# First stage of a four-block image kernel: variances from shifted squares on ScalarE, small loads issued by SyncE, half of the padded copy made during the load

## The chip, the cores and the metric

The kernel runs on one core of a Trainium2 chip. The metric is device time of one execution, in microseconds (us), as the median of several runs. The profile is one further execution, recorded with the hardware profiler.

## The reference, cut to what matters

The input is one float32 image `x` of 256 channels and 112 x 112 pixels. Four blocks follow one another, each on a group norm (32 groups of 8 channels) of the running image, and each added to it. The change lies in the first two.

```python
def _gn(v, G=32, eps=1e-05):
    g = v.reshape(B_, G, C_ // G, H_, W_)
    m = jnp.mean(g, axis=(2, 3, 4), keepdims=True)
    s = jnp.var(g, axis=(2, 3, 4), keepdims=True)
    return ((g - m) / jnp.sqrt(s + eps)).reshape(v.shape)

# _L0_conv_ref: 7x7 window means, one norm over all of them, channel attention, a gate per channel
y = x.reshape(b, c, h_, WIN, w_, WIN).mean(axis=(3, 5))
...
gate = jax.nn.sigmoid(out.mean(axis=-1).reshape(b, c, 1, 1))
return gate * x

# _L1_conv_ref: per channel, two neighbouring max pools of sizes 1, 3, ..., 13, mixed by a score
gap = jnp.mean(x, axis=(2, 3))
hmid = jax.nn.relu(jnp.einsum('bc,ec->be', gap, w1) + b1)
score = jnp.einsum('be,ce->bc', hmid, w2) + b2
...
return frac_b * b_out + frac_s * s_out + x

x = x + _L0_conv_ref(_gn(x), ...)
x = x + _L1_conv_ref(_gn(x), ...)
x = x + _L2_conv_ref(_gn(x), ...)   # token projections, a scan over tokens, a projection back
x = x + _L3_conv_ref(_gn(x), ...)   # a 4x4 filter
```

The first block needs, for each channel, the mean and variance of its 12544 pixels and the sums of its 256 windows of 7 x 7. Everything about the gate, the score and the pool sizes is then arithmetic on 128 x 2 numbers (128 partitions, and two channel tiles of 128 channels each), with the averages over groups done by TensorE. So the whole image must have been read before the first pool can start.

## The kernel before, in words

The image stays in SBUF as `x[128, 2, 12544]`: two channel tiles, one channel on each partition. `program` calls six stages one after the other, each a `Block` of hand-written instruction streams for the five engines, with a barrier of all engines between blocks. Order within an engine is the order of the code; order between engines comes from semaphores.

`load_and_gate` is the first stage. SyncE (SP) issues the image as eight DMAs of 28 rows each, four for each channel tile (L178), and each has its own semaphore. ScalarE (ACT) issues eleven small loads from its own queue: the constants, six vectors of 256 numbers (gamma, beta, wq, wk, wv, b2, L189), the 16 numbers of b1 (L190), the two halves of `w1` transposed (L192), and `w2` transposed (L194). All of these raise one semaphore, `small_loaded`, for which TensorE (PE), ACT and VectorE (DVE) wait before the first group norm. As each image load arrives, DVE runs seven `bn_stats` over 448 pixels each (L259) and four window sums of 7 rows each (L263). When the last is done, two `bn_aggr` (L267) give mean and variance for each channel, a copy (L269) puts them where PE reads them, and a long chain of small steps that goes between DVE, PE and ACT follows: group norm (L92 to L113), the norm over windows, queries and keys, the attention softmax, the gate, the second group norm, the score, and the limits of the pools (L361). In that chain ACT takes square roots (L99), copies transposed queries and keys (`qT`, `kT`, L200 and L201), and evaluates exponentials and a sigmoid.

`max_pools` works on two padded buffers, `pool0` and `pool1` (117 lines of 116 numbers). For each channel tile, GpSimd (POOL) sets the borders of both (L400 to L402), ACT copies the image into one (L409), and DVE waits for both, then applies twelve passes of a shifted maximum over the whole image (L424) and six more passes (L429 to L434). Meanwhile ACT rescales the image in place (L411).

The scalar streams of the two stages, which the change edits most:

Of the kernel before, what the change touches and what calls it, by code (L numbers as in the profile page):

```python
# [115 lines left out]
def load_and_gate(nc, k, a, sem):  # L116

    with ExitStack() as ctx:
# [6 lines left out]
        x, small = k.x, k.small  # L125
        bst = sb("bst", [P, CT, N // BN, 6])
        agg = sb("agg", [P, CT, 2])
        stats = sb("stats0", [P, 2 * CT])
        stats1 = sb("stats1", [P, 2 * CT])
# [26 lines left out]
        x_loaded = [sem(f"x_loaded{i}") for i in range(CT * LOADS)]  # L156
        small_loaded = sem("small_loaded")
        eps_set = sem("eps_set")
        gn = k.norm
# [11 lines left out]
        with nc.Block() as block:  # L171
            @block.sync
            def _(sp):
                xs = a.x.rearrange("a (t p) (l r) w -> (a t) p l (r w)", p=P, r=LOAD_ROWS)
                for t in range(CT):
                    for i in range(LOADS):
                        lo = i * LOAD_ROWS * W
                        sp.dma_start(x[:, t, lo:lo + LOAD_ROWS * W], xs[t, :, i, :]).then_inc(x_loaded[t * LOADS + i], 16)  # L178

            @block.gpsimd  # L180
            def _(pool):
                nc.gpsimd.memset(eps[:], GN_EPS).then_inc(eps_set, 1)

            @block.scalar
            def _(act):

                act.dma_start(k.const[:], a.const).then_inc(small_loaded, 16)
                for dst, src in smalls:
                    act.dma_start(dst[:], src.rearrange("(t p) -> p t", p=P), allow_slow_non_contiguous=True).then_inc(small_loaded, 16)  # L189
                act.dma_start(b1[:], a.l1_b1.rearrange("(e o) -> e o", o=1)).then_inc(small_loaded, 16)  # L190
                for t in range(CT):
                    act.dma_start(w1T[:, t, :], a.l1_w1[:, t * P:(t + 1) * P].rearrange("e p -> p e"),  # L192
                                  allow_slow_non_contiguous=True).then_inc(small_loaded, 16)
                act.dma_start(w2T[:], a.l1_w2.rearrange("c e -> e c"), allow_slow_non_contiguous=True).then_inc(small_loaded, 16)  # L194
                act.wait_ge(small_loaded, n_small + 16)
                act.wait_ge(eps_set, 1)
                group_norm_act(nc, act, gn, X_NORM, chan["var"][:], chan["std"][:], eps[:])
                group_norm_act(nc, act, gn, WINDOW_NORM, tot["var"][:], tot["std"][:], eps[:])
                act.wait_ge(qk_T, 1)
                nc.scalar.copy(qT[:].rearrange("p a b -> p (a b)"), psQ[:])  # L200
# [49 lines left out]
            def _(dve):  # L250
# [3 lines left out]
                for t in range(CT):  # L254
                    for i in range(LOADS):
                        dve.wait_ge(x_loaded[t * LOADS + i], 16)
                        for j in range(LOAD_ROWS * W // BN):
                            n = i * (LOAD_ROWS * W // BN) + j
                            nc.vector.bn_stats(bst[:, t, n, :], x[:, t, n * BN:(n + 1) * BN])  # L259
                        for j in range(LOAD_ROWS // WIN):  # L260
# [4 lines left out]
                step(last)  # L265
                for t in range(CT):
                    step(nc.vector.bn_aggr(agg[:, t, :], bst[:, t, :, :]))  # L267

# [93 lines left out]


def max_pools(nc, k, sem):

# [4 lines left out]
    with ExitStack() as ctx:  # L370
        bufs = [ctx.enter_context(nc.sbuf_tensor(f"pool{i}", [P, LINES, PITCH], F32)) for i in range(2)]
        cleared, copied, based, dve_step = sem("pool_cleared"), sem("pool_copied"), sem("pool_based"), sem("dve_step_pool")
# [20 lines left out]
        with nc.Block() as block:  # L393
            @block.gpsimd
            def _(pool):
                for t in range(CT):
                    if t > 0:
                        pool.wait_ge(dve_step, t * per_tile - 1)
                    for b in bufs:
                        nc.gpsimd.memset(b[:, 0:BEFORE, :], -FMAX)  # L400
                        nc.gpsimd.memset(b[:, BEFORE + H:, :], -FMAX)
                        nc.gpsimd.memset(b[:, BEFORE:BEFORE + H, W:], -FMAX).then_inc(cleared, 1)  # L402

            @block.scalar
            def _(act):
                for t in range(CT):
                    if t > 0:
                        act.wait_ge(dve_step, t * per_tile - 1)
                    nc.scalar.copy(at(t), image(t)).then_inc(copied, 1)  # L409
                    act.wait_ge(copied, t + 1)  # L410
                    nc.scalar.activation(x[:, t, :], x[:, t, :], ACT.Identity, scale=small["c0"][:, t:t + 1],  # L411
                                         bias=small["d"][:, t:t + 1]).then_inc(based, 1)

            @block.vector
            def _(dve):
                step = Steps(dve, dve_step)
                for t in range(CT):
                    b = t
                    dve.wait_ge(cleared, 2 * (t + 1))
                    dve.wait_ge(copied, t + 1)  # L420
                    for rows in (False, True):
# [1290 lines left out]
def program(nc, a):  # L1712

    with ExitStack() as ctx:
# [27 lines left out]

        k.norm = NormSignals(sem)
        load_and_gate(nc, k, a, sem)
        max_pools(nc, k, sem)
        k.bn = sb("block_stats", [P, CT, N // BN, 6])
# [24 lines left out]
```

## Time and profile before

| | |
|---|---|
| median of three runs | 3235.26 us (3231.20 to 3238.64) |
| the profiled execution | 3236.11 us |
| its span, first to last instruction | 3234.3 us |
| mean granted TensorE clock, whole span | 0.712 of full speed |
| DVE busy | 2751.5 us (85% of the span) |
| PE busy | 2192.6 us (68%) |
| ACT busy | 1331.9 us (41%) |
| POOL busy | 1108.9 us (34%) |

The share of busy time is an average over six stages with different limits. The image load and gate take the first 104 us, the pools go on to 597 us, and the projections, the scan over tokens, the projection back and the filter fill the rest. The change touches only the first two, so it is read by stretches of these, in microseconds from the start of the span.

### The profile page before, as it was taken

Reading aid. Unit: us, or ns where it says so; the run is one execution under the profiler, and the core shown is the slowest. Engines: PE = TensorE matmul, PEld = TensorE weight load, DVE = VectorE, ACT = ScalarE, POOL = GpSimd, SP = SyncE. Lnnn points to the kernel's source line nnn. Section 1 sums busy time; section 2 is a strip of 40 time slices with the busy share of each in tenths; the row PEclk is TensorE's granted clock in tenths of the full one; section 3 lists DMA queues with packets and bytes.
Section 4 is the critical chain, followed back from the end, with each engine's and each line's share of the span. In section 5 each row is a group of like instructions: output and inputs, shape, how many; then the busy total and the mean of one; then the engine's idle time right before and its main releaser. Section 6 shows DMA issues by size and latency. Waiting matters only on the chain. (4 is left out here: it accounts for less than half of the span.)

```text
span 3234.3 us, 127310 instructions
## 1 busy us (share of the span) xinstructions
PE 2192.6 (68%) x49112; PEld 1617.7 (50%) x49112; DVE 2751.5 (85%) x10608; ACT 1331.9 (41%) x4829; POOL 1108.9 (34%) x1329
## 2 busy tenths in 40 slices
PE   0000000277777759999999999999999999656689
PEld 0000000144444447777776776777777677423379
DVE  8799999888888868888888888888888888699966
ACT  0300200045555535555455555555555555334355
POOL 0000000068888843333333333333333333244300
PEclk9999999999999965555555555555555555566789
DMA  4000000123333322222222222222222222223212
GB/s 164 0 0 0 0 0 0 53 102 133 133 133 132 129 82 46 46 46 43 46 46 46 46 45 46 43 46 46 46 46 46 45 46 46 72 96 109 68 64 102
DMA packets 379976, 197.15 MB, mean 61 GB/s; under 512 B 260016, under 2 KB 349368, under 8 KB 378296
## 3 DMA queue, kind: packets, MB, share of 16 engines
q1 hardware_dynamic: 369400, 189.38, 20.6%
q8 instruction: 369, 6.05, 0.8%
q10 hardware_dynamic: 10048, 0.43, 0.2%
q14 instruction: 159, 1.30, 0.1%
HBM read 98.14 MB, written 91.52 MB: 59 GB/s over the span
## 5 line engine op out<-in xcount | busy, mean ns | idle before, releaser
L1009 POOL TENSOR_TENSOR scan_lhs<-scan_raw_sb,scan_pair_mask 128x128 f32<-128x128 f32 x392 | 170.4, 455 | 1015.6 <-ACT scan_raw_sb L1048 1015.6
L1071 ACT ACTIVATE scan_sc_root<-scan_st 128x1 f32<-128x1 f32 x784 | 159.0, 203 | 624.2 <-DVE scan_st L1275 619.9
L1149 PE MATMUL scan_z_ps<-scan_grad,scan_lhs_scaled 32*32 32x32 f32 x6264 | 301.9, 246 | 117.6 <-DVE scan_grad L1292 96.2
L1001 POOL TENSOR_SCALAR scan_kq_blocks<-scan_kq_compact,constants 128x256 f32<-128x256 f32 x392 | 356.6, 926 | 9.4 <-DMA scan_kq_compact<-dram_kq_features 9.4
L728 PE MATMUL ps_qk<-constants,proj_w_nat 128*128 128x128 f32 x8 | 2.2, 434 | 510.0 <-DMA proj_b_row<-in_ttt_b_dram 510.0
L1155 PE MATMUL scan_w_ps<-scan_grad,scan_lhs_scaled 32*64 32x32 f32 x6264 | 341.8, 300 | 0.0
L424 DVE SCALAR_TENSOR_TENSOR pool<-pool,limits 128x12768 f32<-128x12768 f32 (+2 forms) x24 | 322.1, 13421 | 12.5 <-ACT pool L409 11.7
L1081 ACT ACTIVATE scan_lhs_scaled<-scan_lhs,scan_sc_rq 128x128 f32<-128x128 f32 x784 | 315.1, 402 | 16.6 <-DVE scan_sc_rq L1280 8.2
L1149 PEld LDWEIGHTS scan_z_ps<-scan_grad,scan_lhs_scaled 32*32 32x32 f32 x6264 | 190.9, 140 | 250.2 <-DVE scan_grad L1292 239.1
L1273 DVE CUSTOM_DVE_ANT_0 scan_sc_y<-scan_z_ps,scan_g_lr 128x32 f32<-128x32 f32 x784 | 149.9, 191 | 174.2 <-PE scan_z_ps L1149 155.9
L1155 PEld LDWEIGHTS scan_w_ps<-scan_grad,scan_lhs_scaled 32*64 32x64 f32 x6264 | 237.2, 199 | 50.2
L1144 PE MATMUL scan_zbar_ps<-scan_w_state,scan_kq_blocks 64*32 64x32 f32 x6272 | 260.1, 248 | 0.7 <-DVE scan_grad L1292 0.7
L1162 PE MATMUL scan_zbar_ps<-scan_grad,scan_lhs_scaled 32*32 32x32 f32 x6272 | 257.5, 246 | 0.0
L728 PEld LDWEIGHTS ps_qk<-constants,proj_w_nat 128*128 128x128 f32 x8 | 1.4, 216 | 510.1 <-DMA proj_b_row<-in_ttt_b_dram 510.0
L1137 PE MATMUL scan_z_ps<-scan_w_state,scan_kq_blocks 64*32 64x32 f32 x6272 | 252.8, 243 | 0.1
L1124 PE MATMUL scan_zbar_ps<-scan_grad_sum,constants 32*32 32x128 f32 x1568 | 248.3, 415 | 0.0
L1292 DVE SCALAR_TENSOR_TENSOR scan_grad<-scan_sc_zc,scan_sc_e,scan_sc_m 128x32 f32<-128x32 f32 x784 | 220.9, 282 | 29.0 <-DVE scan_sc_e L1288 1.1
L1120 PE MATMUL scan_z_ps<-scan_grad_sum,constants 32*32 32x32 f32 x6272 | 242.3, 236 | 0.0
L1285 DVE SCALAR_TENSOR_TENSOR scan_sc_m<-scan_rows,scan_sc_root,scan_sc_yc 128x32 f32<-128x32 f32 x784 | 221.3, 282 | 1.7 <-ACT scan_sc_root L1071 1.4
L1288 DVE CUSTOM_DVE_ANT_0 scan_sc_junk<-scan_z_ps,scan_sc_m,scan_sc_rq 128x32 f32<-128x32 f32 x784 | 196.7, 251 | 28.1
L1082 ACT ACTIVATE scan_sc_rate<-scan_last_rate,scan_sc_rq 128x1 f32<-128x1 f32 x784 | 219.2, 280 | 0.0
L1300 DVE SCALAR_TENSOR_TENSOR scan_grad_sum<-scan_grad,scan_sc_rate,scan_grad_sum 128x32 f32<-128x32 f32 x735 | 188.2, 256 | 27.1 <-DVE scan_grad L1292 1.0
(283 smaller groups left out, 5717.9 us busy)
## 6 DMA issues: line engine op xcount, KB each, us to landing
dram_scan_rows<-proj_row SPq DMA_DIRECT2D x98, 272.0 KB, 2.1
scan_rows<-dram_scan_rows SPq DMA_DIRECT2D x784, 34.0 KB, 2.0
dram_kq_features<-proj_kqT SPq DMA_DIRECT2D x98, 256.0 KB, 2.1
scan_kq_compact<-dram_kq_features SPq DMA_DIRECT2D x196, 128.0 KB, 2.4
image<-in_x_dram SPq DMA_DIRECT2D x8, 1568.0 KB, 19.9
dram_q_tokens<-proj_qk_rotated SPq DMA_DIRECT2D x98, 128.0 KB, 1.7
dram_scan_outputs<-scan_zbar SPq DMA_DIRECT2D x784, 16.0 KB, 1.6
fin_z<-dram_scan_outputs SPq DMA_DIRECT2D x14, 896.0 KB, 5.0
```

The costliest lines, as they stand in the source:

```text
L424: step(nc.vector.scalar_tensor_tensor(out=at(1 - b, 0, 0, r, c), in0=at(b, o, 0, r, c) if rows else at(b, 0, o, r, c), scalar=k.limits[:, ...
L1001: nc.gpsimd.tensor_scalar(kqE[:, p, :, :, j // 2, j % 2, :], kqc[:, j // 2, :, p * CH:(p + 1) * CH, :], k.chan_head[:, j % 2:j % 2 + 1], N ...
L1081: nc.scalar.activation(lhs_s[:, n % 2, :], lhs[:, p, n, :], ACT.Copy, scale=rq[:]).then_inc(lhs_ready, 1)
L1120: nc.tensor.matmul(out[rows_of(r)], k.pair_ones[rows_of(r)], gsum[rows_of(r), w, :], start=True, stop=False)
L1124: return nc.tensor.matmul(zb_ps[half][rows_of(r), first * HD:(first + n) * HD], k.pair_ones[rows_of(r)], gsum[rows_of(r), at:at + n, :].re ...
L1137: last = nc.tensor.matmul(out[rows_of(r)], kqE[half, p, r // 2, n, 0].rearrange("p h t -> p (h t)"), wsb[half, w, r // 2, :], start=False, ...
L1144: nc.tensor.matmul(zbar(n)[rows_of(r)], kqE[half, p, r // 2, n, 1].rearrange("p h t -> p (h t)"), wsb[half, w, r // 2, :], start=(n % HALF ...
L1149: last = nc.tensor.matmul(out[rows_of(r)], pairs[rows_of(r)], grads[rows_of(r)], start=False, stop=True)
L1155: last = nc.tensor.matmul(w_ps[half, r // 2 * 512:r // 2 * 512 + HD], lhs_s[rows_of(r), n % 2, 2 * PW:], grad[rows_of(r), n % 2, :], start ...
L1162: last = nc.tensor.matmul(zbar(n)[rows_of(r)], lhs_s[rows_of(r), n % 2, PW:2 * PW], grad[rows_of(r), n % 2, :], start=False, stop=False, s ...
L1285: nc.vector.scalar_tensor_tensor(out=m[:], in0=u, scalar=root[:], in1=yc[:], op0=ALU.mult, op1=ALU.add).then_inc(m_ready, 1)
L1292: nc.vector.scalar_tensor_tensor(out=grad[:, n % 2, :], in0=zc[:], scalar=e[:], in1=m[:], op0=ALU.mult, op1=ALU.subtract).then_inc(grad_re ...
```

## The change

Six edits go together.

- DVE no longer runs `bn_stats` over the image. For each channel tile it takes `bn_stats` of the first 448 pixels only, and their negated mean becomes a `shift` for each channel.
- ACT squares `x + shift` over each load as it arrives, with the sum of the squares in `square_sums` (eight activations of 128 x 3136).
- The mean now comes from the window sums that DVE computes anyway, and the variance from the sum of squares less the squared distance of mean and shift.
- Five of the small loads (six DMAs: b1, both halves of w1, w2, wv, b2) are issued by SP after the image loads, and no longer by ACT.
- `pool0` is allocated around both stages as `k.padded`. POOL sets its borders in the first stage, and ACT copies the first channel tile into it in four pieces of 28 rows: two between the squares of the second tile, two behind the square root of the window norm.
- In `max_pools`, POOL sets only the borders of `pool1` for the first tile, and ACT's copy and DVE's wait for it are left out for that tile.

```diff
-        bst = sb("bst", [P, CT, N // BN, 6])
+        bst = sb("bst", [P, CT, 6])
...
+        squares = sb("squares", [P, LOAD_ROWS * W])
+        sqsum = sb("square_sums", [P, CT, LOADS])
...
             def _(sp):
...
+                sp.dma_start(b1[:], a.l1_b1.rearrange("(e o) -> e o", o=1)).then_inc(small_loaded, 16)
+                for t in range(CT):
+                    sp.dma_start(w1T[:, t, :], a.l1_w1[:, t * P:(t + 1) * P].rearrange("e p -> p e"),
+                                 allow_slow_non_contiguous=True).then_inc(small_loaded, 16)
+                sp.dma_start(w2T[:], a.l1_w2.rearrange("c e -> e c"), allow_slow_non_contiguous=True).then_inc(small_loaded, 16)
+                for dst, src in smalls[-2:]:
+                    sp.dma_start(dst[:], src.rearrange("(t p) -> p t", p=P), allow_slow_non_contiguous=True).then_inc(small_loaded, 16)
             def _(pool):
                 nc.gpsimd.memset(eps[:], GN_EPS).then_inc(eps_set, 1)
+                borders(nc, k.padded)
             def _(act):
+                def padded(i):
+                    rows = slice(BEFORE + i * LOAD_ROWS, BEFORE + (i + 1) * LOAD_ROWS)
+                    nc.scalar.copy(k.padded[:, rows, 0:W], x[:, 0, i * LOAD_ROWS * W:(i + 1) * LOAD_ROWS * W].rearrange("p (r c) -> p r c", c=W))
...
-                for dst, src in smalls:
+                for dst, src in smalls[:-2]:
...
+                for t in range(CT):
+                    act.wait_ge(shift_ready, t + 1)
+                    for i in range(LOADS):
+                        act.wait_ge(x_loaded[t * LOADS + i], 16)
+                        if t or i:
+                            act.wait_ge(squares_done, t * LOADS + i)
+                        nc.scalar.activation(squares[:], x[:, t, i * LOAD_ROWS * W:(i + 1) * LOAD_ROWS * W], ACT.Square,
+                                             bias=shift[:, t:t + 1], accum_out=sqsum[:, t, i:i + 1]).then_inc(squares_done, 1)
+                        if t == 1 and i < 2:
+                            padded(i)
                 act.wait_ge(small_loaded, n_small + 16)
...
                 group_norm_act(nc, act, gn, WINDOW_NORM, tot["var"][:], tot["std"][:], eps[:])
+                for i in range(2, LOADS):
+                    padded(i)
                 act.wait_ge(qk_T, 1)
...
                         dve.wait_ge(x_loaded[t * LOADS + i], 16)
-                        for j in range(LOAD_ROWS * W // BN):
-                            n = i * (LOAD_ROWS * W // BN) + j
-                            nc.vector.bn_stats(bst[:, t, n, :], x[:, t, n * BN:(n + 1) * BN])
+                        if i == 0:
+                            step(nc.vector.bn_stats(bst[:, t, :], x[:, t, 0:BN]))
+                            step(nc.vector.bn_aggr(agg[:, t, :], bst[:, t, :]))
+                            nc.vector.tensor_scalar(shift[:, t:t + 1], agg[:, t, 0:1], -1.0, None, ALU.mult).then_inc(shift_ready, 1)
...
                 step(last)
-                for t in range(CT):
-                    step(nc.vector.bn_aggr(agg[:, t, :], bst[:, t, :, :]))
+                step(nc.vector.tensor_reduce(out=agg[:, :, 0:1].rearrange("p t o -> p (t o)"), in_=ysum[:], op=ALU.add, axis=AX.X))
+                step(nc.vector.tensor_scalar(agg[:, :, 0:1], agg[:, :, 0:1], 1.0 / N, None, ALU.mult))
+                step(nc.vector.tensor_tensor(off[:], agg[:, :, 0:1].rearrange("p t o -> p (t o)"), shift[:], ALU.add))
+                step(nc.vector.tensor_tensor(off[:], off[:], off[:], ALU.mult))
+                dve.wait_ge(squares_done, CT * LOADS)
+                step(nc.vector.tensor_reduce(out=agg[:, :, 1:2].rearrange("p t o -> p (t o)"), in_=sqsum[:], op=ALU.add, axis=AX.X))
...
+def borders(nc, buf):
+    nc.gpsimd.memset(buf[:, 0:BEFORE, :], -FMAX)
+    nc.gpsimd.memset(buf[:, BEFORE + H:, :], -FMAX)
+    return nc.gpsimd.memset(buf[:, BEFORE:BEFORE + H, W:], -FMAX)
...
-                    for b in bufs:
-                        nc.gpsimd.memset(b[:, 0:BEFORE, :], -FMAX)
...
+                    for b in bufs[1:] if t == 0 else bufs:
+                        borders(nc, b).then_inc(cleared, 1)
...
-                    nc.scalar.copy(at(t), image(t)).then_inc(copied, 1)
-                    act.wait_ge(copied, t + 1)
+                        nc.scalar.copy(at(t), image(t)).then_inc(copied, 1)
+                        act.wait_ge(copied, t)
...
-                    dve.wait_ge(cleared, 2 * (t + 1))
-                    dve.wait_ge(copied, t + 1)
+                    dve.wait_ge(cleared, 2 * t + 1)
+                    if t > 0:
+                        dve.wait_ge(copied, t)
...
+        with nc.sbuf_tensor("pool0", [P, LINES, PITCH], F32) as k.padded:
+            load_and_gate(nc, k, a, sem)
+            max_pools(nc, k, sem)
```

On ACT the head of the first stage moves. Before, `ch_b` is the vector b2, `b` the 16 numbers of b1, and the table load stands ahead of the first square root:

```order
L189 DMA ch_wk<-in_wk_dram 128x2x1
L189 DMA ch_wv<-in_wv_dram 128x2x1
L189 DMA ch_b<-in_l_b_dram 128x2x1
L190 DMA b<-in_l_b_dram 16x1
L192 DMA w1T<-in_l_w_dram 128x16x1 x2
L194 DMA w2T<-in_l_w_dram 16x256x1
L99 ACT_TABLE_LOAD
L99 ACTIVATE ch_std<-ch_var,eps 128x2
L99 ACTIVATE tot_std<-tot_var,eps 128x1
L200 COPY qT<-ps_1 128x512
```

Now, with `pool` the padded buffer `k.padded`:

```order
L205 DMA ch_wk<-in_wk_dram 128x2x1
L212 ACT_TABLE_LOAD
L212 ACTIVATE squares,square_sums<-image,shift 128x3136 x5
L201 COPY pool<-image 128x28x112
L212 ACTIVATE squares,square_sums<-image,shift 128x3136
L201 COPY pool<-image 128x28x112
L212 ACTIVATE squares,square_sums<-image,shift 128x3136 x2
L99 ACT_TABLE_LOAD
L99 ACTIVATE ch_std<-ch_var,eps 128x2
L99 ACTIVATE tot_std<-tot_var,eps 128x1
L201 COPY pool<-image 128x28x112 x2
L223 COPY qT<-ps_1 128x512
```

Six DMA issues have left ACT's stream, and eight squares, one table load and four copies have come in; a table load still stands ahead of the first square root.

On DVE the same stage now reads as follows (before, each of the eight loads had seven BN_STATS and four TENSOR_REDUCE, with two BN_AGGR at the end):

```order
L281 BN_STATS bst<-image 128x6
L282 BN_AGGR agg<-bst 128x2
L283 TENSOR_SCALAR shift<-agg 128x1
L287 TENSOR_REDUCE ysum<-image 128x16 x16
L290 TENSOR_REDUCE agg<-ysum 128x2
L291 TENSOR_SCALAR agg<-agg 128x2
L292 TENSOR_TENSOR mean_off_shift<-agg,shift 128x2
L293 TENSOR_TENSOR mean_off_shift<-mean_off_shift 128x2
L295 TENSOR_REDUCE agg<-square_sums 128x2
L296 SCALAR_TENSOR_TENSOR agg<-agg,mean_off_shift 128x2
L300 COPY stats<-agg 128x2x2
```

The first four rows come twice, once for each channel tile; the window sums (L287, before L263) are as many as before, and the seven rows at the end take the place of the two BN_AGGR and the copy.

## Rows read from the trace of the kernel before

**Rows 1.** Busy by stretch: length, PE, PEld, DVE, ACT, POOL; clock, DMA share, GB/s.

```profile
8.10:36.90 28.80, 0.00 (x0) 0.00 (x0) 28.77 (x45) 0.00 (x0) 0.00 (x0) 1.00 1.01 378
36.90:67.90 31.00, 0.00 (x0) 0.00 (x0) 30.82 (x48) 0.00 (x0) 0.00 (x0) 1.00 0.11 1
104.10:114.80 10.70, 0.00 (x0) 0.00 (x0) 0.00 (x0) 10.67 (x2) 2.00 (x6) 1.00 0.00 1
```

**Rows 2.** Timeline of DVE while the image arrives: start us, duration us, operation.

```profile
8.12 3.79 DVE L259 BATCH_NORM_STATS2 bst<-image 128x6 f32<-128x448 f32 x7 [8.12 <-DMA image<-in_x_dram]
...
62.14 3.58 DVE L263 TENSOR_REDUCE ysum<-image 128x16 f32<-128x784 f32 x4
65.75 1.86 DVE L267 BATCH_NORM_AGGREGATE agg<-bst 128x2 f32<-128x168 f32 x2
67.65 0.17 DVE L269 COPY stats<-agg 128x4 f32<-128x4 f32 x1
```

**Rows 3.** DMAs of the first stage: issues, then us from issue to landing.

```profile
L178 SPq DMA_DIRECT2D image<-in_x_dram x8: 403/479/653, 0.7 to 4.4; - x8
...
DMA to landing us min/median/max: 7.4/19.9/32.5
...
image<-in_x_dram SPq DMA_DIRECT2D x1, 1568.0 KB, 21.5
...
ch_wk<-in_wk_dram ACTq DMA_DIRECT2D x1, 1.0 KB, 33.2
...
w2T<-in_l_w_dram ACTq DMA_DIRECT2D x1, 16.0 KB, 6.3
```

**Rows 4.** Timeline of the chain that follows the statistics.

```profile
67.97 0.56 PE L92 MATMUL ps<-stats,constants 128*128 128x4 f32 x2 [67.97 <-DVE stats L269]
...
70.34 1.28 ACT L99 ACT_TABLE_LOAD   x1 [70.34 <-DVE ch_var L111]
...
80.59 0.69 DVE L297 TENSOR_REDUCE ch_vbar<-y 128x2 f32<-128x512 f32 x1
...
83.33 0.59 ACT L200 COPY qT<-ps 128x512 f32<-128x512 f32 x1 [6.10 <-PE ps L226]
...
88.28 0.19 ACT L204 ACTIVATION_READ_ACCUMULATOR ex<-sm,ch_nmx 128x1 f32 x1
```

**Rows 5.** Timeline from the last limits to the first pool pass.

```profile
103.02 0.17 DVE L361 TENSOR_SCALAR limits<-limits 128x12 f32<-128x12 f32 x1
...
104.10 10.64 ACT L409 COPY pool<-image 128x12544 f32<-128x12544 f32 x1 [6.49 <-PEq L171]
...
104.64 0.48 POOL L402 MEMSET pool<- 128x448 f32 x1
...
114.86 148.13 DVE L424 SCALAR_TENSOR_TENSOR pool<-pool,limits 128x12656 f32<-128x12656 f32 x11 [11.68 <-ACT pool L409]
```

**Rows 6.** Timeline at the end of the pools and the start of the next stage.

```profile
583.86 13.28 DVE L434 SCALAR_TENSOR_TENSOR image<-pool,coef_cb,image 128x12544 f32<-128x12544 f32 x1
597.63 0.39 SPq L618 DMA_DIRECT2D proj_w_nat<-in_q_w_dram  x1
...
607.11 1.11 PE L728 MATMUL ps_qk<-constants,proj_w_nat 128*128 128x128 f32 x4 [509.96 <-DMA proj_b_row<-in_ttt_b_dram]
```

**Rows 7.** Single lines: durations in ns (min/median/max), first and last start in us.

```profile
L709 ACT ACTIVATE proj_sq<-image,coef_gb,coef_ga x196: 477/478/481, 644.3 to 1136.8; 128x128 f32 x184, 128x128 f32<-128x128 f32 x12
...
L411 ACT ACTIVATE image<-image,coef_d,coef_c x2: 10842/10842/10843, 114.8 to 353.4; 128x12544 f32<-128x12544 f32 x2
...
L409 ACT COPY pool<-image x2: 10645/10647/10649, 104.1 to 342.7; 128x12544 f32<-128x12544 f32 x2
...
L259 DVE BATCH_NORM_STATS2 bst<-image x56: 606/608/627, 8.1 to 61.6; 128x6 f32<-128x448 f32 x56
```

**Rows 8.** Timeline of ACT's own queue: DMA issues, start us and duration us.

```profile
5.07 7.12 ACTq L189 DMA_DIRECT2D ch_b<-in_l_b_dram  x1
...
36.65 1.26 ACTq L194 DMA_DIRECT2D w2T<-in_l_w_dram  x1
```

More of the change, by code:

```diff
@@ L125, in load_and_gate @@
         x, small = k.x, k.small
-        bst = sb("bst", [P, CT, N // BN, 6])
+        bst = sb("bst", [P, CT, 6])
         agg = sb("agg", [P, CT, 2])
+        shift = sb("shift", [P, CT])
+        off = sb("mean_off_shift", [P, CT])
+        squares = sb("squares", [P, LOAD_ROWS * W])
+        sqsum = sb("square_sums", [P, CT, LOADS])
         stats = sb("stats0", [P, 2 * CT])
@@ L157, in load_and_gate @@
         small_loaded = sem("small_loaded")
+        shift_ready, squares_done = sem("shift_ready"), sem("squares_done")
         eps_set = sem("eps_set")
@@ L182, in _ @@
                 nc.gpsimd.memset(eps[:], GN_EPS).then_inc(eps_set, 1)
+                borders(nc, k.padded)
             @block.scalar
             def _(act):
+                def padded(i):
+                    rows = slice(BEFORE + i * LOAD_ROWS, BEFORE + (i + 1) * LOAD_ROWS)
+                    nc.scalar.copy(k.padded[:, rows, 0:W], x[:, 0, i * LOAD_ROWS * W:(i + 1) * LOAD_ROWS * W].rearrange("p (r c) -> p r c", c=W))
                 act.dma_start(k.const[:], a.const).then_inc(small_loaded, 16)
-                for dst, src in smalls:
+                for dst, src in smalls[:-2]:
                     act.dma_start(dst[:], src.rearrange("(t p) -> p t", p=P), allow_slow_non_contiguous=True).then_inc(small_loaded, 16)
-                act.dma_start(b1[:], a.l1_b1.rearrange("(e o) -> e o", o=1)).then_inc(small_loaded, 16)
                 for t in range(CT):
-                    act.dma_start(w1T[:, t, :], a.l1_w1[:, t * P:(t + 1) * P].rearrange("e p -> p e"),
-                                  allow_slow_non_contiguous=True).then_inc(small_loaded, 16)
-                act.dma_start(w2T[:], a.l1_w2.rearrange("c e -> e c"), allow_slow_non_contiguous=True).then_inc(small_loaded, 16)
+                    act.wait_ge(shift_ready, t + 1)
[7 more added lines that the diff above has]
+                            padded(i)
                 act.wait_ge(small_loaded, n_small + 16)
@@ L265, in _ @@
                 step(last)
-                for t in range(CT):
-                    step(nc.vector.bn_aggr(agg[:, t, :], bst[:, t, :, :]))
+                step(nc.vector.tensor_reduce(out=agg[:, :, 0:1].rearrange("p t o -> p (t o)"), in_=ysum[:], op=ALU.add, axis=AX.X))
[4 more added lines that the diff above has]
+                step(nc.vector.tensor_reduce(out=agg[:, :, 1:2].rearrange("p t o -> p (t o)"), in_=sqsum[:], op=ALU.add, axis=AX.X))
+                step(nc.vector.scalar_tensor_tensor(out=agg[:, :, 1:2].rearrange("p t o -> p (t o)"),
+                                                    in0=agg[:, :, 1:2].rearrange("p t o -> p (t o)"), scalar=1.0 / N, in1=off[:],
+                                                    op0=ALU.mult, op1=ALU.subtract))
                 nc.vector.tensor_copy(stats[:].rearrange("p (s t) -> p t s", t=CT), agg[:]).then_inc(gn.stats, 1)
@@ L361, in _ @@
                 step(nc.vector.tensor_scalar(lim[:], lim[:], FMAX, None, ALU.mult))
+def borders(nc, buf):
+    nc.gpsimd.memset(buf[:, 0:BEFORE, :], -FMAX)
+    nc.gpsimd.memset(buf[:, BEFORE + H:, :], -FMAX)
+    return nc.gpsimd.memset(buf[:, BEFORE:BEFORE + H, W:], -FMAX)
 def max_pools(nc, k, sem):
     with ExitStack() as ctx:
-        bufs = [ctx.enter_context(nc.sbuf_tensor(f"pool{i}", [P, LINES, PITCH], F32)) for i in range(2)]
+        bufs = [k.padded, ctx.enter_context(nc.sbuf_tensor("pool1", [P, LINES, PITCH], F32))]
         cleared, copied, based, dve_step = sem("pool_cleared"), sem("pool_copied"), sem("pool_based"), sem("dve_step_pool")
@@ L398, in _ @@
                         pool.wait_ge(dve_step, t * per_tile - 1)
-                    for b in bufs:
-                        nc.gpsimd.memset(b[:, 0:BEFORE, :], -FMAX)
-                        nc.gpsimd.memset(b[:, BEFORE + H:, :], -FMAX)
-                        nc.gpsimd.memset(b[:, BEFORE:BEFORE + H, W:], -FMAX).then_inc(cleared, 1)
+                    for b in bufs[1:] if t == 0 else bufs:
+                        borders(nc, b).then_inc(cleared, 1)
             @block.scalar
@@ L1743, in program @@
         k.norm = NormSignals(sem)
-        load_and_gate(nc, k, a, sem)
-        max_pools(nc, k, sem)
+        with nc.sbuf_tensor("pool0", [P, LINES, PITCH], F32) as k.padded:
+            load_and_gate(nc, k, a, sem)
+            max_pools(nc, k, sem)
         k.bn = sb("block_stats", [P, CT, N // BN, 6])
```

## The prediction

> **What bounds the kernel now.** I read busy time by stretch first. While the image arrives, from 8.1 to 36.9 us, the DMA engines are full (share 1.01, 378 GB/s) and DVE is busy for 28.77 of 28.80 us; then for another 31 us DVE is busy for 30.82 us, the DMAs are nearly idle (0.11), and PE and ACT do nothing at all [rows 1]. So the load ends at about half of the stage and DVE alone sets the rest. The timeline says with what: on each of eight loads, seven `bn_stats` and four window sums (3.79 and 3.58 us as merged rows), the last window sum ending at 65.72 us, then 1.86 us of `bn_aggr` and a copy [rows 2]. The last image DMA is issued at about 4.4 us and lands 32.5 us later, at 36.9 us; the first of the second tile, issued at about 2.9 us, lands 21.5 us later, at 24.4 us [rows 3]. PE can start the group norm only at 67.97 us [rows 4].
>
> From there a serial chain of small steps runs to the limits (end 103.19 us), and then the next stage starts with an exposed copy: ACT pads the image for 10.64 us and DVE's first pool pass waits 11.68 us, to 114.86 us [rows 5]. In that stretch DVE has nothing [rows 1]. Behind it DVE's pool passes are back to back to 597.14 us, and the next stage's first load is issued only at 597.63 us, after the barrier, and PE waited until then for it and its companions [rows 6]. So nothing behind the pools can have started early, and each microsecond won or lost ahead of them moves the end by one microsecond.
>
> **The change, part by part.** DVE's share of a load falls from 11 instructions to four window sums, 3.58 us, below the load's own pace: from 24.4 to 36.9 us are three loads, 4.2 us each. So DVE follows the DMAs and ends its sums 3.58 us after the last landing, at 36.9 + 3.6 = 40.5 us. `bn_stats` took 606 to 627 ns whether the DMAs ran or not [rows 7], so I charge nothing for reading while data arrives. On the first load of each tile come the shift's three steps: one `bn_stats` of 0.61 us and two small ones that I price like the copy of 0.17 us [rows 2] with a gap, 1.0 us in all. Then come a reduction of 512 elements (like L297, 0.69 us [rows 4]) and three small steps of 0.2 us: 41.8 us.
>
> ACT is the other arm. A square of 3136 elements is not in the trace, but its shape is bracketed by L709 (128 elements, a Square, 0.478 us) and L411 (12544, 10.842 us) [rows 7]: (10.842 - 0.478)/12416 = 0.835 ns for an element, so 0.478 + 3008 x 0.000835 = 2.99 us. With the accumulator's read, 0.19 us [rows 4], that overlaps it a little, I take 3.1 us, as each square also waits for the one before. A copy of 28 rows is a quarter of L409 with a little fixed cost, between 2.66 and 2.8 us; I take 2.7. ACT keeps up with the first tile (3.1 against 4 us). On the second it starts at 24.4 + 1.0 = 25.4 us and does four squares and two copies in one piece: 25.4 + 4 x 3.1 + 2 x 2.7 = 43.2 us. That is later than DVE's 41.8, so **the squares end the stage**; DVE adds a reduction, one step and the copy (0.65 us), PE starts at 44.0 us. The table load for Square, like that of L99 1.28 us [rows 4], fits between the first landing and the first shift. At best, were the squares free, DVE and the small loads would give 43.0 us.
>
> The Trainium skill's "ScalarE: Activation LUTs" (What ACT_TABLE_LOAD costs) gives 280 ns + 0.833 ns an element for an activation with a pointer bias, an estimate of 2.89 us for this square. By that the late tile would end 0.4 us earlier, and the sum would be larger by as much.
>
> The **small loads** now queue on SP behind the image. ACT is thereby free at about 3.7 us; before, its issues were stuck until 37.9 us [rows 8], which would have kept it from squaring at all. When do they land? Before, the last vector that stays on ACT, wk, was issued at 3.1 us and landed at 36.3; w2, issued last, landed at 36.65 + 6.3 = 42.95 [rows 3, 8]. What landed in these 6.65 us are the six DMAs that the change moves, 8720 elements (256 + 256 + 16 + 2 x 2048 + 4096). I let the same tail follow the last image load: 36.9 + 6.65 = 43.6 us, just hidden by the squares. The lower bound is 42.95. The upper bound, each of the six landing only after the one before, at the 6.3 us of w2, is 36.9 + 37.8 = 74.7 us; I stay near the lower end because before these DMAs did flow together. Behind the small loads SP has nothing to do until the stage ends; PE, ACT and DVE all wait for them.
>
> The first part therefore moves PE's start from 67.97 to 44.0: **-23.9 us**. The two remaining table loads and all small steps stay.
>
> The **padded copy**: two pieces lie in the squares' arm and are counted there. The other two, 5.4 us, stand between the square root of the window norm and the copy of `qT`, where ACT waited 6.10 us for PE's transposes [rows 4]: hidden with 0.7 us to spare, and if that cover were gone they would cost at most 5.4. DVE's first pass then waits only for POOL's borders of `pool1`, which take as long as the first buffer's did: the third ends at 104.64 + 0.48 = 105.12, against 114.86 [rows 5]: **-9.7 us**. The borders of `pool0`, three memsets on a POOL that is idle while the image arrives, cost nothing: nobody reads them for 100 us. The rescaling of the image (L411) starts 10.6 us earlier in the stage beside the first pass, as it did before, and is needed twelve passes later. ACT's copy takes the same 10.645 to 10.649 us with DVE idle (first) and busy (second) [rows 7], so I price no quarrel between the two.
>
> The sum: -23.9 - 9.7 = -33.6 us. The profiled execution took 3236.1 us, 0.8 above the median of the runs; so 3202.5 by the profile, 3201.7 from the median. I say **3202 us**.
>
> **The rivals.**
> *The two late pieces of the copy don't fit.* If ACT reaches them later than I think, or PE's transposes end sooner, up to 5.4 us return, and the time is 3207. For it speaks the thin margin of 0.7 us; against it that all times there were measured, in the same order.
> *The small loads become the bound.* A landing between 44 and 74.7 us costs up to 30.7 us, so up to 3233. For it: they are single-element transfers and now start behind eight loads of 1568 KB. Against it: they already landed after the image, by 6 us.
> *Slower: the element loads crawl.* One vector of 256 elements once held ACT's queue for 7.12 us [rows 8]. If SP's queue issued at that pace throughout, 8720 elements are 34 such pieces, 242 us, and the group norm would start at 279 us: 235 us later than I say, 3437 us. It turns slower than before as soon as they land after 44.0 + 33.6 = 77.6 us. Against it: that pace held only while image data was flowing; w2's 4096 elements were issued in 1.26 us once it had ended [rows 8].
> *The change doesn't do what it says:* squares on ACT are no quicker than `bn_stats` on DVE, or slow DVE or the load beside them, so that the stage still ends near 68 us. Then only the 9.7 us of the copy are left: 3226 us. Against it: an idle ACT at 3.1 us a load stands against 3.79 us on a full DVE [rows 1, 2], and L259 and L409 are even in every company [rows 7]. The Trainium skill's "ScalarE: Activation LUTs" (Rules for kernel authors) sends additions and multiplications to VectorE and not to ScalarE, which speaks for this rival.
>
> **How the numbers follow.** The forecast, both gains within some 3 us: 0.78. The copy exposed: 0.08. Late small loads: 0.08, of which 0.03 leave less than 0.2% (6.5 us, about what a measurement of this kernel can tell from no change). Squares that don't pay: 0.03. Crawling loads: 0.03. The range 3196 to 3212 takes in the best case of the first stage (43.0 instead of 44.0, 1 us), a spread of the runs of some 4 us to either side, the exposed copy, and small loads as late as about 50 us; 0.16 lies outside. Faster 0.94, same 0.03, slower 0.03.
>
> **What would show it.** Right: the eight window-sum groups end near 40.5 us, each following its load; squares of about 3 us, the last ending near 43.2; PE's L92 starts near 44 us and is released by DVE's copy or a small load, within a microsecond of each other; the copy of `qT` is still released by PE; DVE's first pool pass starts about 2 us after the limits, released by POOL; from there on all stages keep their lengths. Wrong: L92 released by a DMA well after 44 us; squares over 3.5 us or window sums over 1 us each; `qT` released by nothing but ACT's own copies; a first pool pass that waits longer than the borders; or a later stage that changes its length by more than the 4 us by which runs differ.

## The result: 3189.4 us, a stage that the change does not touch became 10 us shorter

The changed kernel takes 3189.36 us (median of 4 runs, 3186.28 to 3191.62) against 3234.80 us of the kernel before: a ratio of 0.9861 (95% interval 0.9845 to 0.9876). That is faster, as forecast, but 12.6 us faster than the 3202 forecast and below the range. The profiled execution took 3189.16 us, its span 3187.4 us, 46.9 less than before. The trace splits these 46.9 us into three:

| stretch | before | after | difference | forecast |
|---|---|---|---|---|
| start to the first load of the next stage | 597.63 | 562.62 | -35.0 | -33.6 |
| projection stage, from POOL's memset of `proj_row` to that of `scan_grad_sum` | 564.0 | 553.7 | -10.3 | 0 |
| everything behind | 2072.6 | 2071.0 | -1.6 | 0 |

### The first stage went as forecast

Timeline of DVE and PE in the kernel after (columns as in [rows 2]; PEld is the weight load):

```profile
36.32 3.60 DVE L287 TENSOR_REDUCE ysum<-image 128x16 f32<-128x784 f32 x4 [0.41 <-DMA image<-in_x_dram]
...
42.83 0.16 DVE L295 TENSOR_REDUCE agg<-square_sums 128x2 f32<-128x8 f32 x1 [1.60 <-ACT squares L212]
...
43.22 0.17 DVE L300 COPY stats<-agg 128x4 f32<-128x4 f32 x1
...
43.51 0.50 PEld L92 LDWEIGHTS ps<-stats,constants 128*128 128x128 f32 x2 [43.51 <-DMA ch_b<-in_l_b_dram]
43.54 0.56 PE L92 MATMUL ps<-stats,constants 128*128 128x4 f32 x2 [43.54 <-DVE stats L300]
```

The last window sums start as their load lands, at 36.32 us, and end at 39.92; after a reduction and three small steps DVE waits 1.60 us for ACT's squares. Its copy is done at 43.39, and PE starts at 43.54 us instead of 67.97 [rows 4]: -24.4, forecast -23.9. The trace names the last small load (`ch_b`, which is b2) at PE's weight load, but that DMA was in by then. Its issue:

```profile
39.51 0.47 SPq L190 DMA_DIRECT2D ch_b<-in_l_b_dram  x1
```

Its size and its time from issue to landing:

```profile
ch_b<-in_l_b_dram SPq DMA_DIRECT2D x1, 1.0 KB, 3.3
```

It landed at 39.51 + 3.3 = 42.8 us, 0.6 ahead of the end of DVE's copy. So the squares end the stage, and the small loads are 0.6 us short of doing so.

ACT in the same kernel:

```profile
36.63 2.90 ACT L212 ACTIVATE squares<-image,shift 128x3136 f32<-128x3136 f32 x1
39.45 0.19 ACT L212 ACTIVATION_READ_ACCUMULATOR squares<-image,shift 128x1 f32 x1
39.72 2.91 ACT L212 ACTIVATE squares<-image,shift 128x3136 f32<-128x3136 f32 x1
42.54 0.19 ACT L212 ACTIVATION_READ_ACCUMULATOR squares<-image,shift 128x1 f32 x1
...
53.12 5.50 ACT L201 COPY pool<-image 128x3136 f32<-128x3136 f32 x2
59.33 0.59 ACT L223 COPY qT<-ps 128x512 f32<-128x512 f32 x1 [0.70 <-PE ps L249]
```

A square takes 2.91 us (forecast 2.99) and the next starts 3.09 us later. The two late pieces of the padded copy are over at 58.6 us, and the copy of `qT` is still released by PE, with 0.70 us of idle time where 6.10 were before [rows 4]. The cover held, with the margin forecast.

The start of the pools and of the next stage:

```profile
78.12 0.17 DVE L392 TENSOR_SCALAR limits<-limits 128x12 f32<-128x12 f32 x1
...
79.36 0.48 POOL L398 MEMSET pool<- 128x448 f32 x1
79.87 13.40 DVE L460 SCALAR_TENSOR_TENSOR pool<-pool,limits 128x12656 f32<-128x12656 f32 x1 [1.58 <-POOL pool L398]
...
562.62 0.37 SPq L654 DMA_DIRECT2D proj_w_nat<-in_q_w_dram  x1
```

The first pool pass waits 1.58 us for POOL's borders and no longer 11.68 us for ACT [rows 5]. Its start moved by 114.86 - 79.87 = 34.99 us, and the next stage's first load by 597.63 - 562.62 = 35.01 us [rows 6]. So between these two places nothing was lost or won.

### The projection stage did not keep its length

Busy time by stretch (columns as in [rows 1]) over that stage, first of the kernel before, then of the one after:

```profile
597.70:1161.70 564.00, 378.55 (x1618) 251.31 (x1618) 491.30 (x1157) 264.17 (x696) 405.68 (x397) 0.97 0.34 124
```

```profile
562.70:1116.40 553.70, 376.82 (x1618) 250.73 (x1618) 491.19 (x1157) 264.40 (x696) 395.17 (x397) 0.95 0.34 127
```

The instructions are as many on every engine, and DVE and ACT are busy as long to within 0.3 us. Only POOL is busy for 10.5 us less, about what the stage is shorter. The granted clock of TensorE did not rise (0.97, 0.95), so it is no faster PE. By lines, POOL's difference is in one instruction: the power of -1/2 that turns a variance into 1/standard deviation (`proj_st`, 128 x 1; line 658 before, line 694 after), once for each of 98 token tiles. What the trace says of that line, before:

```profile
L658 POOL TENSOR_TENSOR proj_st<-proj_st,proj_minus_half x98: 552/680/787, 652.3 to 1147.5; 128x1 f32<-128x1 f32 x98
...
who waited for it (us, times):
  DVE proj_qk L838: 43.8, 98
```

and after:

```profile
L694 POOL TENSOR_TENSOR proj_st<-proj_st,proj_minus_half x98: 549/660/681, 618.0 to 1102.4; 128x1 f32<-128x1 f32 x98
...
who waited for it (us, times):
  DVE proj_qk L874: 23.5, 52
```

(Durations in ns, min/median/max, then first and last start.) Before, DVE waited for it in every tile, after in 52 of 98. Two neighbouring tiles in the timeline show what differs. Before:

```profile
805.03 0.43 DVE L818 TENSOR_TENSOR proj_u<-proj_qk_rotated,proj_g_row 128x256 f32<-128x256 f32 x1
805.08 0.79 POOL L658 TENSOR_TENSOR proj_st<-proj_st,proj_minus_half 128x1 f32<-128x1 f32 x1 [0.28 <-DVE proj_st L813]
...
810.08 0.43 DVE L818 TENSOR_TENSOR proj_u<-proj_qk_rotated,proj_g_row 128x256 f32<-128x256 f32 x1
810.23 0.68 POOL L658 TENSOR_TENSOR proj_st<-proj_st,proj_minus_half 128x1 f32<-128x1 f32 x1 [0.28 <-DVE proj_st L813]
```

After:

```profile
807.64 0.55 POOL L694 TENSOR_TENSOR proj_st<-proj_st,proj_minus_half 128x1 f32<-128x1 f32 x1 [0.28 <-DVE proj_st L849]
807.70 0.42 DVE L854 TENSOR_TENSOR proj_u<-proj_qk_rotated,proj_g_row 128x256 f32<-128x256 f32 x1
...
812.41 0.42 DVE L854 TENSOR_TENSOR proj_u<-proj_qk_rotated,proj_g_row 128x256 f32<-128x256 f32 x1
812.56 0.68 POOL L694 TENSOR_TENSOR proj_st<-proj_st,proj_minus_half 128x1 f32<-128x1 f32 x1 [0.28 <-DVE proj_st L849]
```

DVE's next instruction behind the variance, the scaled keys (`proj_u`, two operands of 256 elements), starts either just ahead of POOL's power or just behind it. Where the keys start 0.05 us ahead, the power takes 0.79 us; 0.15 us ahead, 0.68; 0.06 us behind, 0.55. In both held cases it ends some 0.4 us after the keys end (805.03 + 0.43 = 805.46, the power's end 805.87; 810.51 and 810.91). Put side by side for all 98 tiles, 96 powers before start behind the keys and end 0.39 to 0.42 us after them; the other two have no keys near and take 0.55 to 0.57 us. After, the keys come behind the power in every second tile, 46 of 98. The loop takes two tiles in one pass, so this is one of the two copies of the keys in the loop. Its start moved by 0.1 us, and the tile's time from 5.15 us (805.08 to 810.23) to 4.92 us (807.64 to 812.56). 46 times 0.23 us are 10.6 us.

The Trainium skill's "SBUF — State Buffer" (Who interferes with whom) has a rule for this pair: a VectorE instruction with two inputs in SBUF and a GpSimd instruction that reads SBUF contend, and the one that comes second waits. The trace agrees where the keys come first; the 0.4 us by which the power then outlasts the keys are less than the 0.55 us that it takes alone, so it is not held as a whole. In the other order the trace does not agree, and the measurement decides: the keys, 0.05 us or more behind the power, keep their 0.42 us. The longest keys seen behind a power took 0.45 us, in one tile each of e4 and e8 below, where they started 0.01 us after it.

So the open question was why the keys of one parity start 0.1 us later in a stage whose code the change leaves alone.

### The profile page after: what moved, and what is told of

It is laid out like the page before. It is cut to its first block and busy times, and to the rows that moved or that the text cites. A ratio compares the mean times of both kernels' runs of the same rounds, so it can differ in the third digit from the quotient of the medians.

```text
span 3187.4 us, 127292 instructions
## 1 busy us (share of the span) xinstructions
PE 2188.0 (69%) x49112; PEld 1615.4 (51%) x49112; DVE 2727.1 (86%) x10562; ACT 1358.3 (43%) x4849; POOL 1101.6 (35%) x1329
## 5 line engine op out<-in xcount | busy, mean ns | idle before, releaser
L1328 DVE SCALAR_TENSOR_TENSOR scan_grad<-scan_sc_zc,scan_sc_e,scan_sc_m 128x32 f32<-128x32 f32 x784 | 212.8, 271 | 28.8 <-DVE scan_sc_e L1324 0.9
```

## The experiments

"The stage" is the projection stage, from memset to memset as in the table. The experiments ran in three groups, each on another chip, and the kernel before, run beside each, took 3237.18 us (e1 to e4), 3239.21 us (e5 to e8) and 3235.48 us (e9 and e10). So totals of different groups are compared by their ratio to the kernel before, and what a change is worth is read from the traces.

The theories after the result were: **place**, that the 46 instructions fewer on DVE put the loop at another place of DVE's program (counted there, 316 instructions ahead of the loop, 362 before), and that its issue depends on the place; **numbers**, that two more semaphores shift something; **timing**, that the earlier or later arrival of the engines sets their phase; and for the mechanism itself **start order**, that the power is long because the keys start ahead of it.

**e1: the change, with DVE's loop back at 362.** 92 waits that are already met become 46 instructions on DVE, behind the last step of the first stage.

```diff
+                for _ in range(92):
+                    dve.wait_ge(gate_ready, 1)
```

> The changed kernel plus 92 waits on DVE that are met already (46 instructions), at the end of the first stage, so that DVE's instructions of all later stages stand as far from the program's start as in the kernel before (the projection loop at instruction 362 instead of 316). Placement theory (the 12 us that I did not forecast come from where DVE's loop in the projection stage stands in its program): that stage, from POOL's memset of the rows to its memset of the scan's sums, goes back from 553.7 to 564.0 us, its odd pow from 0.55 to 0.79 us, and the time is 3189.4 + 10.3 + some 2 us for the waits = 3202 us. Rival (it comes from the squares, the copies, the loads or their timing): the stage stays at 553.7 us, and the time is 3189.4 + 2 = 3191.5 us.

Measured 3207.39 us (ratio to the kernel before 0.9908, 0.9892 to 0.9925). The waits cost 5.3 us themselves (`proj_row` memset at 568.0 instead of 562.7; I had allowed 2). The stage is back at 564.6 us, with the power at 554/681/787 ns. The place theory stands.

**e2: the kernel before, with 18 instructions more.** 36 such waits, the loop at 380, which is 64 further than 316.

```diff
+                for _ in range(36):
+                    dve.wait_ge(gate_ready, 1)
```

> The kernel before plus 36 such waits on DVE (18 instructions) at the end of the first stage: DVE's projection loop moves from instruction 362 to 380, which leaves the same remainder as the changed kernel's 316 for 64 and every smaller power of two. Placement theory: the projection stage falls from 564.0 to 553.7 us with nothing else changed, and the time is 3234.8 - 10.3 + 1 = 3225.5 us. Rival: 564.0 us for the stage, 3235.8 us in all.

Measured 3239.45 us, ratio 1.0004 (0.9995 to 1.0014), the stage 564.7 us. That the short stage returns every 64 instructions is refuted.

**e3: the kernel before, with the two semaphores of the change, unused.**

```diff
+        shift_ready, squares_done = sem("shift_ready"), sem("squares_done")
```

> The kernel before with two semaphores declared and never used in the first stage, as the changed kernel has two more, so that all later semaphores get other numbers. Numbers theory: the projection stage falls to 553.7 us, 3224.5 us in all. Placement theory: it stays at 564.0 us, 3234.8 us in all.

Measured 3235.97 us in one run, the stage 563.6 us. The numbers theory falls.

**e4: the change without the early copy.** The padded copy and its borders go back into the pools; the new statistics and the small loads on SP stay.

```diff
-                borders(nc, k.padded)
...
-                        if t == 1 and i < 2:
-                            padded(i)
...
-                for i in range(2, LOADS):
-                    padded(i)
...
-                    for b in bufs[1:] if t == 0 else bufs:
+                    for b in bufs:
...
+                    nc.scalar.copy(at(t), image(t)).then_inc(copied, 1)
+                    act.wait_ge(copied, t + 1)
...
-                    dve.wait_ge(cleared, 2 * t + 1)
+                    dve.wait_ge(cleared, 2 * (t + 1))
+                    dve.wait_ge(copied, t + 1)
```

> The changed kernel with the padded copy put back into the pools (ACT's whole copy and the borders of both buffers there, none in the first stage). By the prediction's sum PE's first norm matmul stays at 43.5 us and the first pool pass starts 9.7 us later, so 3189.4 + 9.7 = 3199 us, if the projection stage stays at 553.7 us. If ACT's two copies between the squares were what ends the first stage, PE starts up to 5.4 us earlier and the time is 3194 us or more. DVE's projection loop stands one instruction further (317); by the placement theory the stage may or may not change, by up to 10.3 us.

Measured 3212.45 us (ratio 0.9921, 0.9904 to 0.9938). Timeline:

```profile
42.58 0.50 PEld L92 LDWEIGHTS ps<-stats,constants 128*128 128x128 f32 x2 [42.58 <-DMA ch_b<-in_l_b_dram]
...
78.78 10.64 ACT L439 COPY pool<-image 128x12544 f32<-128x12544 f32 x1 [6.12 <-PEq L176]
...
89.54 13.40 DVE L454 SCALAR_TENSOR_TENSOR pool<-pool,limits 128x12656 f32<-128x12656 f32 x1 [11.28 <-ACT pool L439]
```

DVE waits 11.28 us ahead of the first pool pass, 9.70 more than the 1.58 of the changed kernel: forecast 9.7. Without the two pieces among the squares the statistics are ready at 41.50 us, and PE then starts at 42.58, 0.96 sooner, released by the small load b2: behind the squares the small loads are the next bound, about 1 us away. On balance the early copy is thus worth some 8.7 us. That the first pass starts 9.67 us later all the same (89.54 instead of 79.87) is chance: the eight matmuls of the attention scores took 2.05 us in this execution and 1.16 in that of the changed kernel. They took 2.08 in e6, whose first stage is the changed kernel's, and 1.16 in e5, whose first stage is that of the kernel before, so their length goes with the execution and not with the change. And the stage is long again (563.9 us): the loop now stands at 317, one further than in the change.

**e5 and e6: the keys started behind the power**, in the kernel before and in the changed one. The same two lines at the head of the keys' step, waits for the rotary table that was loaded long ago, delay only when the keys issue.

```diff
                 def scaled_keys(s, p, h):
+                    for _ in range(4):
+                        dve.wait_ge(rope_loaded, 16)
```

> The kernel before with four waits that are met already ahead of DVE's scaled keys (L818) in the projection loop, so that they start after POOL's pow and not before it. Start-order theory (pow takes 0.55 us where the scaled keys start after it, 0.68 to 0.79 us where they start before it): pow falls to about 0.55 us on every token tile, a tile takes 4.92 us instead of 5.05 and 5.15 in turn, and the projection stage falls from 564.0 to about 564.0 - 98 x 0.18 = 546 us, 3236 - 17 = 3219 us in all. Rival (the pow's length belongs to its buffer or to something else in the changed kernel; the start order only goes with it): pow keeps 0.68 and 0.79 us, the stage 564 us or a little more for the waits, 3236 us or more in all.

> The changed kernel with the same four waits. Start-order theory: both parities of the loop at 4.92 us, the projection stage falls from 553.7 to about 546 us, 3189.4 - 7 = 3182 us in all, below both kernels. Rival: the stage stays at 553.7 us or goes back to 564 us, 3189 to 3200 us.

e5 took 3220.64 us (ratio 0.9944, 0.9927 to 0.9960), with the stage at 547.8 us; e6 took **3184.96 us** (0.9834, 0.9818 to 0.9850), with the stage at 546.7 us. The power in e5, then in e6:

```profile
L658 POOL TENSOR_TENSOR proj_st<-proj_st,proj_minus_half x98: 547/548/806, 652.1 to 1130.5; 128x1 f32<-128x1 f32 x98
...
  DVE proj_qk L840: 2.3, 4
```

```profile
L694 POOL TENSOR_TENSOR proj_st<-proj_st,proj_minus_half x98: 547/548/806, 618.1 to 1096.5; 128x1 f32<-128x1 f32 x98
...
  DVE proj_qk L876: 2.3, 4
```

Its median is 548 ns in both, and DVE waits for it 4 times in 98. In the loop the keys start 0.04 to 0.12 us behind the power in both parities, and are as long as before (0.42 to 0.43 us). Start order is confirmed. With it in hand the place makes no difference: the loops of e5 and e6 stand at 362 and 316, and their stages differ by 1.1 us. e6 is the fastest version found. How far it lies under the changed kernel is less certain, as the two were not run side by side: the medians differ by 4.4 us, the ratios to the kernel before by 0.0027, some 9 us, and their intervals overlap. By the spans of the profiled runs (3183.2 and 3187.4) it is 4.2: its stage is 7.0 us shorter, starts 0.9 us later (563.6) by the matmuls named under e4, and the stages behind it took 1.9 us more, which no run here explains and which is within what runs differ by.

**e7: the change, 10 us later.** POOL clears full lines of `pool1` for the first tile and not only their ends, so that the pools and all behind them start later; no instruction is added or moved.

```diff
-def borders(nc, buf):
+def borders(nc, buf, col=W):
...
-    return nc.gpsimd.memset(buf[:, BEFORE:BEFORE + H, W:], -FMAX)
+    return nc.gpsimd.memset(buf[:, BEFORE:BEFORE + H, col:], -FMAX)
...
-                        borders(nc, b).then_inc(cleared, 1)
+                        borders(nc, b, 0 if t == 0 else W).then_inc(cleared, 1)
```

> The changed kernel with POOL's last border memset of the first channel tile made as wide as the line (112 x 116 elements instead of 112 x 4), so that the pools start some 10 us later and no instruction of any engine moves in its program. Placement theory: the projection stage stays at 553.7 us, and the time is 3189.4 plus the delay, some 3200 us. Timing theory (the stage's length hangs on when it starts): the stage goes back to 564 us, some 3210 us.

Measured 3199.23 us in one run; the stage starts 10.5 us later and is 553.5 us long, with the power at 547/660/679 ns. The timing theory falls.

**e8: the change, with one more instruction on DVE.** As e1, with 2 waits instead of 92: the loop at 317.

```diff
+                for _ in range(2):
+                    dve.wait_ge(gate_ready, 1)
```

> The changed kernel with two waits that are met already at the end of DVE's first stage: one instruction, some 0.1 us, and DVE's projection loop at instruction 317 instead of 316, with all other engines where the changed kernel has them. Placement theory (DVE's own place): the projection stage goes back to 564 us and odd pows to 0.79 us, 3199.7 us in all. If the place of ACT's, SP's or POOL's instructions or the squares' stage itself made the difference: 553.7 us, 3189.5 us.

Measured 3203.66 us in one run; the stage starts 0.2 us later than in the changed kernel (562.9 us) and is 564.4 us long, with the power at 548/679/786 ns. One instruction that waits for nothing, 500 us ahead of the loop, costs 10.7 us in it. Of the theories named, e7 and this leave only the place.

**e9: the change, with all small loads on ACT again.**

```diff
-                sp.dma_start(b1[:], a.l1_b1.rearrange("(e o) -> e o", o=1)).then_inc(small_loaded, 16)
...
-                for dst, src in smalls[:-2]:
+                for dst, src in smalls:
...
+                act.dma_start(b1[:], a.l1_b1.rearrange("(e o) -> e o", o=1)).then_inc(small_loaded, 16)
...
```

> The changed kernel with all small loads issued by ACT again, ahead of its squares. By the prediction ACT is then held until 37.9 us, eight squares of 3.1 us and two copies of 2.7 us end at 68.1 us, and PE's first norm matmul starts at about 68.8 us instead of 43.5: 25.3 us lost, some 3215 us in all. If ACT's queue were not held by its issues (the loads moved only for their landing), PE would start within 2 us of 43.5. DVE's projection loop stands at 316, as in the changed kernel, while ACT's (106) and SP's (46) stand elsewhere: by the placement theory with DVE's own place the projection stage stays at 553.7 us.

Measured 3213.81 us in one run. ACT and its queue:

```profile
35.98 1.41 ACTq L203 DMA_DIRECT2D w2T<-in_l_w_dram  x1
37.48 1.28 ACT L210 ACT_TABLE_LOAD   x1 [37.48 <-issue]
38.78 2.91 ACT L210 ACTIVATE squares<-image,shift 128x3136 f32<-128x3136 f32 x1
...
68.27 0.19 ACT L210 ACTIVATION_READ_ACCUMULATOR squares<-image,shift 128x1 f32 x1
```

Stuck in its issues to 37.4 us, ACT squares all eight loads after the image has landed; PE starts at 69.28 us (forecast 68.8), later than in the kernel before. So the new statistics win nothing while ACT issues the small loads ahead of its squares, as the prediction argued from [rows 8]. The projection stage, whose DVE program is the changed kernel's, stays short: 552.6 us.

**e10: the kernel before, with its loop at 444**, that is 128 further than 316, by 164 waits.

```diff
+                for _ in range(164):
+                    dve.wait_ge(gate_ready, 1)
```

> The kernel before with 164 met waits (82 instructions) on DVE at the end of the first stage, so that its projection loop stands at 444 = 316 + 128. If the place that matters recurs every 128 instructions (64 was ruled out), the projection stage falls from 564.0 to 553.7 us in a kernel that has nothing of the change, and the time is 3236 - 10.3 + some 9 for the waits = 3235 us. If not, 564 us for the stage, 3245 us in all.

```profile
L660 POOL TENSOR_TENSOR proj_st<-proj_st,proj_minus_half x98: 547/659/680, 659.9 to 1144.2; 128x1 f32<-128x1 f32 x98
```

Measured 3229.90 us in one run, beside 3235.48 of the kernel before. The waits delay the stage by 7.9 us, and yet the kernel is faster: the stage is 552.7 us long. The short stage thus appears in a kernel that holds nothing of the change. It was seen at 316 and 444, and not at 317, 362 and 380. The clock does not sort the runs: the clock granted to TensorE over the stage is 0.97 in the kernel before (long) and in e9 and e10 (short), and 0.95 in e2 (long) and in the changed kernel (short).

## Why the prediction was wrong

The terms of the sum held; the step that carried them to the end of the kernel did not.

- **What bounds the start, and the first part (-23.9): right.** PE moved by -24.4 us. (From 67.97 to the 44.0 forecast is 24.0 and not 23.9.) ACT began the second tile at 25.43 us, as forecast, and ended it at 42.73 instead of 43.2: a square holds ACT for 3.09 us where another square follows, and for 2.91 where a copy does, against 3.1 forecast for each. A square alone took 2.91 us, against 2.99 by interpolation between [rows 7]. The Trainium skill's "ScalarE: Activation LUTs" (What ACT_TABLE_LOAD costs), which gave 2.89 us as an estimate, was the nearer of the two; the measured 2.91 us decide.
- **The squares end the stage: right**, with the small loads 0.6 us behind, as e4 shows, too: with the squares' arm 1.9 us shorter (statistics at 41.50 instead of 43.39) PE starts only 0.96 us sooner, with the landing of b2.
- **The small loads must leave ACT: right** (e9).
- **The chain between: kept.** From PE's start to the end of the limits are 34.75 us, against 35.22. The 0.5 us to the good are luck: the eight matmuls named under e4 took 1.16 us in this execution and 2.08 in that of the kernel before, and another step lost 0.4.
- **The padded copy (-9.7): right** at the pools, 9.70 us in e4. In the pair of traces the time from the limits to the first pass fell by 11.67 - 1.58 = 10.1 us; the 0.4 beyond the copy come from POOL, which starts its borders 0.5 us after the limits instead of 0.9.
- **"From there on all stages keep their lengths": wrong.** The sum put everything behind the pools at nothing, on the premise that each microsecond ahead of the pools moves the end by one. The premise held as far as the next stage's first load (-34.99 became -35.01), and then the projection stage changed by -10.3 us. The argument looked only at who waits for whom across the barrier. It did not ask whether a loop behind the barrier runs the same when the instructions ahead of it in DVE's program are fewer, and the difference of two start times of 0.1 us in that loop decides over 10 us.
- **The rivals.** None of the four came. The cover over the late copies held with its 0.7 us; the small loads landed at 42.8 us, just under the lower bound of 42.95; the squares paid.

With the 35.0 us up to the next stage and the 10.3 us in it, 1.6 us of the 46.9 remain behind; the runs of one kernel differ by 5 us, so I read nothing into them. The forecast would have been 3200.3 by the measured size of its own terms (3235.3 - 35.0): inside its range.

What stays open is why the place of the loop delays the keys of one parity. The experiments fix that it is the count of DVE's instructions ahead of the loop (e7 and e8, with e3 and e10), and that the delay works through the start order (e5, e6); they do not show what in the issue of instructions makes the 0.1 us. That the power is held by a shared path to memory is argued from its constant 0.4 us behind the keys' end, and was not isolated.

## What to carry to other kernels

Read the stages that an edit does not touch as well: a change of their length is a finding about the loop in them, and their busy time by engine tells at once which instruction to look at. Where a short GpSimd instruction on the critical path is released together with a VectorE instruction that nobody waits for yet, see which of the two starts first: here 0.1 us of order was worth 0.23 us in a tile, and two lines that hold VectorE back (e6) took 7 us out of the stage on top of the change, and 16 us out of that of the kernel before (e5). And before an engine is given work on arriving data, look at what its own DMA queue makes it wait for; in e9 that alone undid a gain of 25 us.

## What the runs showed of the hardware that I had not expected

- GpSimd's power on 128 x 1 takes 0.55 us when it starts ahead of VectorE's 128 x 256 multiplication, 0.68 and 0.79 us when it starts 0.15 and 0.05 us behind it; in the held cases it ends 0.39 to 0.42 us after the multiplication ends. The multiplication takes 0.42 to 0.43 us either way, but for one tile each of e4 and e8 (0.45).
- One instruction more on VectorE ahead of a loop moved that stage from 553.7 to 564.4 us (e8); the short form was seen again 128 instructions further (e10) and not 64 further (e2).
- Met waits are not free: 46 instructions of them cost 5.3 us (e1), 82 cost 7.9 us (e10), about 0.1 us each.
- Eight matmuls of the same code took 1.16 us in some executions (the changed kernel, e5) and 2.08 in others (the kernel before, e6).
